# Applying the first graph convolution on VectorE at beat 11 instead of beat 8 of each period

## What was changed

VectorE does its part of the convolution at beat 11 of the period and not at beat 8. The instructions are the same, in the same number; between beats 8 and 11 VectorE runs sort instructions, which before stood behind this part. TensorE's and ScalarE's beats stay as they were.

```diff
@@ -614,7 +614,7 @@
                             stt(out=offset[:, :], in0=moments[:, :, 0], scalar=-1.0, in1=scale[:, :], op0=ALU.mult,
                                 op1=ALU.mult).then_inc(scaled, 1)
-                        elif b == 8 and new is not None:
+                        elif b == 11 and new is not None:
                             dve.wait_ge(out_in_psum, new + 1)
                             for j in range(QUAD):
                                 last = stt(out=act_out[:, j], in0=mix_ps[:, j], scalar=inv[:, 2 * QUAD + j:2 * QUAD + j + 1],
```

## The program it belongs to

```python
def _L0_gnn_ref(x, adj, weight, bias):
    d_inv_sqrt = (jnp.sum(adj, axis=-1) + 1e-05) ** (-0.5)
    adj_norm = d_inv_sqrt[..., :, None] * adj * d_inv_sqrt[..., None, :]
    support = jnp.einsum('bni,io->bno', x, weight)
    return jnp.einsum('bnm,bmo->bno', adj_norm, support) + bias
...
# L0_ffn: h = x @ W_gat; softmax of leaky_relu(a_src[src] + a_dst[dst]) over the
# edges of each dst; scores -> gates; sum over 4 experts of
# gate * (gelu(x @ W1[e] + b1[e]) @ W2[e] + b2[e])
```

## Where the time went without the edit

| | |
|---|---|
| time, median of 3 | 4893.28 us (4890.43 to 4896.97) |
| the profiled execution's own time | 4907.66 us |
| its span | 4906.0 us |
| VectorE (DVE) busy | 3967.4 us, 81% |
| TensorE (PE) busy | 3166.3 us, 65% |
| ScalarE (ACT) busy | 1710.3 us, 35% |
| first slices of the span, busy tenths of DVE | 8899999988 |
| the same slices, PE | 4888888885 |

### Profiler output for the unedited kernel

One profiled execution on the slowest core, in us unless ns is written; L12 is line 12 of the kernel. 1 busy time (PEld: TensorE's weight loads), 2 busy tenths in 40 slices (PEclk: granted clock), 3 DMA queues, 4 the chain that ended last, 5 costly groups with the idle time before them and its releaser, 6 DMA issues. The chain is left out here.

```text
span 4906.0 us, 75859 instructions
## 1 busy us (share of the span) xinstructions
PE 3166.3 (65%) x24126; PEld 2494.3 (51%) x24126; DVE 3967.4 (81%) x10161; ACT 1710.3 (35%) x3160; POOL 1344.6 (27%) x1430
## 2 busy tenths in 40 slices
PE   4888888885122222222222215999999999999998
PEld 3555555553122222222222104777777777777777
DVE  8899999988677777777777764888888888888875
ACT  2444555453011111111111103454444544544444
POOL 0000000000477777777777300111111111111111
PEclk9777999887555555555555557999999999999999
DMA  2121112121011111111111021111111111111100
GB/s 88 58 66 64 60 53 71 53 66 65 11 12 11 11 11 11 11 11 11 11 11 11 7 75 60 44 44 44 47 50 49 46 45 44 44 50 44 33 14 10
DMA packets 279297, 187.52 MB, mean 38 GB/s; under 512 B 85957, under 2 KB 238945, under 8 KB 278778
## 3 DMA queue, kind: packets, MB, share of 16 engines
q1 hardware_dynamic: 235770, 148.38, 10.3%
q0 software_dynamic: 43264, 35.74, 4.4%
HBM read 111.11 MB, written 72.89 MB: 38 GB/s over the span
## 5 line engine op out<-in xcount | busy, mean ns | idle before, releaser
L1040 POOL DMA_INDIRECT att_rows<-table,att_edges x1152 | 1090.4, 947 | 398.0 <-issue 351.3
L1076 PE MATMUL att_sums_ps<-att_msg_parts,att_hot 128*128 128x60 bf16 x1152 | 80.8, 234 | 864.2 <-DVE att_msg_parts L1226 864.2
L1076 PEld LDWEIGHTS att_sums_ps<-att_msg_parts,att_hot 128*128 128x128 bf16 x1152 | 61.6, 125 | 875.8 <-DVE att_msg_parts L1226 875.8
L396 PEld LDWEIGHTS one_share_ps<-one_w,one_hid 128*128 128x128 f32 x2048 | 309.8, 239 | 115.8 <-issue 115.8
L396 PE MATMUL one_share_ps<-one_w,one_hid 128*128 128x128 f32 x2048 | 340.1, 334 | 0.0
L1165 DVE TENSOR_TENSOR att_hot<-att_const_ps,att_near_f 128x2304 bf16<-128x2304 f32 x129 | 329.9, 2558 | 4.4
L372 POOL DMA_DIRECT2D sorted_edges<-sort_pairs x2 | 2.7, 1370 | 1205.7 <-DVE sort_pairs L740 1205.7
L1088 ACT COPY att_hotT<-att_hotT_ps 128x640 bf16<-128x640 bf16 (+1 forms) x258 | 152.2, 642 | 492.5 <-PE att_hotT_ps L1050 492.5
L443 PE MATMUL one_hid_ps<-one_xnT,one_w 128*128 128x512 f32 x512 | 255.1, 629 | 15.8 <-ACT one_hid L528 15.8
L2031 PE MATMUL hy_bank<-hy_uT,hy_in_wT 128*128 128x256 f32 x1024 | 235.3, 383 | 0.0
L2103 PE MATMUL hy_bank<-hy_yg,hy_mix_w 128*128 128x256 f32 x1024 | 234.2, 382 | 1.1 <-DVE hy_yg L2478 1.1
(11 more groups left out here) (474 smaller groups left out, 8783.7 us busy)
## 6 DMA issues: line engine op xcount, KB each, us to landing
shares<-one_share SPq DMA_DIRECT2D x32, 1024.0 KB, 4.2
hy_share<-shares SPq DMA_DIRECT2D x112, 256.0 KB, 2.7
att_rows<-table,att_edges POOLq DMA_INDIRECT x1152, 2.4
one_x<-in_x SPq DMA_DIRECT2D x32, 256.0 KB, 3.3
one_adj<-in_adj SPq DMA_DIRECT2D x32, 256.0 KB, 3.5
adj_turned<-one_adjT SPq DMA_DIRECT2D x32, 256.0 KB, 4.5
x<-one_xo SPq DMA_DIRECT2D x32, 256.0 KB, 2.4
hy_x<-x SPq DMA_DIRECT2D x32, 256.0 KB, 3.2
```

What stands on the lines that cost most here:

```text
L396: last = nc.tensor.matmul(share_ps[:, j % 2, k // HID], hid[:, k, j * P:(j + 1) * P], w2_sb[:, k // HID, k % HID], start=False, stop=(k % ...
L1040: nc.gpsimd.indirect_dma_start(out=rows[:, u, t, :], out_offset=None, in_=table, in_offset=bass.IndirectOffsetOnAxis(ap=edges[:, u, 0, t, ...
L1076: last = nc.tensor.matmul(sums_of(u % 2), hot[:, u % 2, t], msg_parts[:, u % 2, t], start=(t == 0), stop=(t == TILES - 1))
```

## Expected

The prediction took VectorE to bound the first stage. Of its 80.7 us wait, 8 us stay and 18 us come back, so 55 us are gained: 4893 - 55 = 4838 us, range 4812 to 4868 us.

## Measured

Run time went down by 1.1%.

With VectorE's part at beat 11 the kernel takes 4837.73 us (median of 4 runs, 4833.6 to 4841.14) against 4892.34 us before (4 runs, 4890.43 to 4896.97). The ratio is 0.9887, with a 95% interval of 0.987 to 0.9904: 54.6 us or 1.1% faster. The profiled execution took 4836.01 us, its span is 4834.3 us.

The account below looks back on a forecast made before the run.

Parts of the forecast that it names:

- VectorE bounds the stage: First stage, 60 to 1180 us: VectorE sets the pace, busy for 1024.8 of 1120 us.
- its one large wait is on the path: Ahead of the convolution's scale and bias (L620): VectorE waits 80.7 us for TensorE's second product; gain nearly all on the path.
- the sort work ahead of the wait: Before VectorE's wait at L620: three beats put 4.4 sort instructions of 1.23 us, 5.4 us, ahead of it.
- 8 us of wait to stay: At L620: a mean wait of 2.9 us is hidden whole, the longest leaves some 3 us; 8 us stay in all.
- nobody needs the residual sum soon: After the convolution: TensorE next uses that bank nine beats on; store and next loads have most of a period of room.
- ScalarE's wait for VectorE's statistics: First stage: ScalarE waits 164.9 us, 5.7 us each time; this shrinks by what VectorE gains.
- 18 us come back: First stage: TensorE has less room in shorter periods, so 18 us of wait return at L620, roots or turned data.
- The rival that the gain comes from TensorE's clock: First stage: a rival from the experiments, that TensorE's risen granted clock gives the gain; no chance was given.

## Review

### Why the prediction was right, and which of its steps failed

The main cause of the measured 54.6 us is that VectorE, which sets the pace of the first stage, no longer stands still at the convolution: that wait went from 66.0 and 80.7 us in two traces of the kernel before to 7.9 us, and the sort ended 59.1 and 75.2 us earlier. Two runs confine the cause to this wait. With the beat left at 8 and one expert product moved behind the convolution on TensorE, so that its result comes sooner, the kernel took 4828.18 us and the wait was 6.6 us. With VectorE's part moved by one beat instead of three, it took 4865.02 us and the wait was 34.4 us.

These are all traces together, one of each kernel and two of the kernel before. A beat is the one at which VectorE does its part of the convolution, 8 in the kernel before. The chain is counted from the timelines, from the end of VectorE's scales to the end of TensorE's second product, in the mean of the 32 units; the sort's end is the start of its first store (L372). "Product moved" is the kernel with one expert product behind the convolution; in those with the longer chain TensorE issues two of a period's bias products twice.

| | chain, us | wait, us | sort's end, us | end less wait, us |
|---|---|---|---|---|
| before, first trace | 12.0 | 80.7 | 1207.3 | 1126.6 |
| before, second trace | 11.5 | 66.0 | 1191.2 | 1125.2 |
| beat 9 | 11.3 | 34.4 | 1156.8 | 1122.4 |
| beat 11 (after) | 11.6 | 7.9 | 1132.1 | 1124.2 |
| beat 14 | 11.8 | 6.6 | 1130.4 | 1123.8 |
| beat 8, product moved | 7.2 | 6.6 | 1127.6 | 1121.0 |
| beat 8, longer chain | 13.2 | 117.0 | 1242.9 | 1125.9 |
| beat 11, longer chain | 13.8 | 29.8 | 1158.8 | 1129.0 |

The sort's end less this one wait stays within 8 us, 1121.0 to 1129.0 us, while the wait runs from 6.6 to 117.0 us. The wait is the cause of nearly all that differs between these kernels in the first stage.

Point by point:

- The prediction said that VectorE bounds the stage and that its one large wait is on the path. Right: the end of the sort moved by what the wait lost, counted from either trace of before. One reading was a little off: of the 80.7 us, which it put into the stretch from 60 us on, 6.6 us are the first unit's and end at 56.8 us.
- It put the sort work ahead of the wait at 5.4 us (4.4 instructions of 1.23 us). That is a little too much. In the trace of after 4.25 more instructions a unit lie ahead of the wait in the mean, and the instructions start 1.13 to 1.14 us apart though each is on record for 1.22, so it is 4.8 us in the mean; in the period near 200 us of that trace four of them run between the old and the new place, from 197.52 to 202.06, 4.5 us. The Trainium skill, Perfetto Trace Analysis, section on the per-instruction lifecycle, says that a record runs until the write is acknowledged, while the next instruction may already begin its prefetch before that. The trace agrees: the one that starts at 197.52 is on record until 198.73, and the next starts at 198.65. So an instruction in a run of its like is priced here by the distance of starts.
- It took 8 us of wait to stay. 7.9 us stayed, but for another reason than the one given. It wasn't the tail of the long waits, of which 1.3 us were left; it was 6.6 us of the first unit, whose beats are all called ahead of the sort. With the part at beat 14 that 6.6 us stood there still.
- It said that nobody needs the residual sum soon. Right: moved on to beat 14 the kernel took 4834.25 us, the same within the interval.
- It said that ScalarE's wait for VectorE's statistics, 164.9 us in the first trace of before, shrinks by what VectorE gains. In the same stretch of the trace of after, 0 to 1150 us, it was 135.1 us, 29.8 us less, while VectorE's wait lost 72.8 us; so ScalarE kept more room than was forecast.
- It let 18 us come back, as TensorE would have too little room in shorter periods. This step failed: next to nothing came back. VectorE's waits at the roots and at the turned data grew by 3 us at most, and in the table the sort's end less the wait is no later at beat 9, 11 and 14 (1122.4 to 1124.2 us) than before (1125.2 and 1126.6 us). With 2.24 us of extra TensorE work in each period the kernel at beat 11 lost 24.9 of the added 72 us; so some 47 us found room, and the old work alone did not reach the edge.
- The number came out at 4838 us against 4837.73 by luck, as two errors cancelled. The 80.7 us were read from an execution of 4907.66 us, 15 us above the median; a second trace showed 66.0 us. From there, 66.0 - 7.9 = 58.1 us, with nothing coming back, gives 4834 us. A term read from a profiled execution belongs to that execution's time, and the sum should have started from 4907.66 us (4907.66 - 72.8 gives 4835 us) or been scaled down; the 18 us stood in for that.

The rival that the gain comes from TensorE's clock doesn't carry it. The clock did rise, and the busy time of TensorE's same work fell. The busy times by stretch have the stage from 56.5 us to the end of the sort (us; PE, PEld, DVE, ACT, POOL busy; PEclk; DMA share; GB/s) in the first trace of before:

```profile
56.50:1208.00 1151.50, 954.00 (x4270) 629.26 (x4268) 1055.65 (x1650) 548.83 (x1033) 0.71 (x1) 0.85 0.19 59
```

The same stretch of the trace after, with the same products:

```profile
56.50:1133.00 1076.50, 899.66 (x4270) 590.35 (x4269) 1053.31 (x1651) 546.41 (x1033) 0.87 (x1) 0.91 0.20 63
```

But the chain that VectorE waits for did not become shorter with it in any way that matters: 11.6 us in the mean after, against 12.0 and 11.5 us in the two traces of before. And hiding alone, with every wait of before left as long as it was, gives nearly the whole: of the 80.7 and 66.0 us, what exceeds 4.5 us in a single wait, with the first unit's 6.6 us, sums to 15.8 and 10.7 us, and 7.9 us were measured. By this count, which is worked out and was not isolated by a run, the clock can have added the difference, 3 to 8 us.

What the lower clock costs is seen in the period near 200 us of the first trace of before: the bias product took 2.07 us and the expert products 3.78 us, against 1.12 and 2.05 us elsewhere in that trace, which is near the factor of two between 2.4 and 1.2 GHz. Why the stage's clock rose stays open. In that period TensorE stood 4.08 us for ScalarE's copy, but the clock was at its lower level before that stand, while TensorE was busy (first row), and stayed there through it (second row):

```profile
193.80:195.00 1.20, 1.20 (x8) 1.20 (x7) 1.20 (x2) 0.00 (x0) 0.00 (x0) 0.50 0.00 0
195.60:199.60 4.00, 0.00 (x0) 0.00 (x0) 3.97 (x7) 3.65 (x10) 0.00 (x0) 0.50 0.00 0
```

In the trace of after the order was the other one. A stand of 2.63 us for the same copy fell into a stretch at full clock, and the lower level came behind it:

```profile
184.00:193.00 9.00, 6.37 (x38) 4.31 (x36) 8.93 (x13) 4.71 (x12) 0.00 (x0) 1.00 0.00 0
193.80:196.80 3.00, 3.00 (x16) 3.00 (x16) 3.00 (x4) 0.00 (x0) 0.00 (x0) 0.50 0.00 0
```

The Trainium skill, TensorE: Matmul & The Clock Gate, Part 1, says that the throttled state is the default and that activity releases it. Over the whole stage the traces agree in direction, 0.85 with the waits and 0.91 without; these two periods don't show that one particular stand lowered the clock.

### What to carry to other kernels

When engines meet once a period, look at the one large wait of the engine that sets the pace, and compare the length of the chain it waits for with the work it has in the meantime. If independent work stands behind the wait, moving the consumer back by more than the typical wait gains nearly all of it; reordering the producers, where another unit's work stands in the chain, gained as much here; both together were not tried. Take the wait from more than one trace, or from one whose own time is near the median, before it goes into a sum.

### What the runs showed of the hardware that was not expected

The kernel before, with identical work, waited 66.0 us in one execution and 80.7 us in another at the same place, and took 4884.54 to 4908.88 us in 8 runs on one chip. More than half of these 14.7 us lies in a single unit, the 28th, and goes with the clock: it waited 8.46 us in the first trace and not at all in the second. TensorE was busy without a gap in both, first at the lower level, then at full clock:

```profile
964.80:980.00 15.20, 15.20 (x47) 10.24 (x47) 11.41 (x10) 5.33 (x12) 0.00 (x0) 0.50 0.00 0
959.00:968.00 9.00, 9.00 (x56) 6.48 (x56) 8.83 (x12) 5.29 (x13) 0.00 (x0) 1.00 0.00 0
```

The same bias product and expert products of this unit's period, in the first trace and in the second:

```profile
970.48 2.07 PE L393 MATMUL one_share_ps<-one_b_row,one_ones_row 1*128 1x512 f32 x2
972.48 3.78 PE L396 MATMUL one_share_ps<-one_w,one_hid 128*128 128x128 f32 x16
```

```profile
962.01 1.12 PE L393 MATMUL one_share_ps<-one_b_row,one_ones_row 1*128 1x512 f32 x2
963.06 2.05 PE L396 MATMUL one_share_ps<-one_w,one_hid 128*128 128x128 f32 x16
```

The added TensorE work was cheaper than counted at beat 8 too: 72 us at the full clock cost 59.5 us, with the granted clock of 60 to 1080 us at 0.86, as in the first trace of the kernel before.
